# A gate and up tile's rank products in one run of four, with two block products and the sums of results moved by a tile

**Profile.** How to read it: one execution, slowest core, us unless ns; L and a number is a source line. 1 busy time by engine, 2 the same in 40 slices (tenths; PEclk the granted TensorE clock), 3 DMA queues, 4 the chain that set the end, 5 groups by cost and what they waited for, 6 DMA issues and landing times.

```text
span 3672.9 us, 45541 instructions; the slowest of 8 cores (3661.3 to 3672.9 us)
## 1 busy us (share of the span) xinstructions
PE 3592.4 (98%) x16680; PEld 1570.4 (43%) x17016; DVE 1994.8 (54%) x2808; ACT 677.7 (18%) x775; POOL 312.3 (9%) x589
## 2 busy tenths in 40 slices
PE   7999999999999999999999999999999999999998
PEld 3444444444444444444444444444444444444443
DVE  3534345334433475566656656566566565665655
ACT  2344443444410211010100100101001010010011
POOL 1000000000000000010111010110110011000100
PEclk9999999999999999999999999999999999999999
DMA  7555444444478154654565455545644556445543
GB/s 122 94 90 97 79 70 81 79 73 78 75 167 133 32 115 71 106 83 76 99 123 91 84 120 93 112 90 100 126 83 80 122 100 126 81 89 121 94 78 123
DMA packets 103607, 354.17 MB, mean 96 GB/s; under 512 B 11616, under 2 KB 12896, under 8 KB 100192
## 3 DMA queue, kind: packets, MB, share of 16 engines
q0 software_dynamic: 82448, 296.39, 46.6%
q1 hardware_dynamic: 20944, 54.85, 5.1%
HBM read 633.92 MB, written 13.63 MB: 176 GB/s over the span
## 4 chain that ended last, share of the span: by engine, by line
PE 94%; DMA 3%; issue 1%; DVE 1%; ACT 0%; SPq 0%; POOL 0%; DVEq 0%; ACTq 0%; POOLq 0%
PE P L492 36%; PE P L616 20%; PE P L423 19%; PE P L380 9%; PE P L451 4%; PE P L715 2%; DMA BIG<-bo 1%; PE P L702 1%; PE P L632 1%; DMA BIG<-xt 1%; PE P L592 1%; PE P L573 1%; DMA BIG<-wstream 1%; PE P L624 1%; PE P L475 0%
## 5 line engine op out<-in xcount | busy, mean ns | idle before, releaser
L492 PE MATMUL P<-BIG 128*128 128x512 bf16 x6030 | 1355.6, 379 | 16.4 <-DVE BIG L1012 3.3
L492 PEld LDWEIGHTS P<-BIG 128*128 128x128 bf16 x6160 | 587.2, 98 | 737.8 <-issue 56.2
L616 PE MATMUL P<-BIG 128*128 128x512 bf16 x3437 | 786.5, 379 | 5.2 <-issue 0.8
L423 PE MATMUL P<-BIG 128*128 128x512 bf16 x3136 | 687.6, 379 | 3.4
L616 PEld LDWEIGHTS P<-BIG 128*128 128x128 bf16 x3520 | 338.4, 98 | 416.8 <-issue 18.7
L423 PEld LDWEIGHTS P<-BIG 128*128 128x128 bf16 x3200 | 313.1, 98 | 377.5
L380 PE MATMUL P<-BIG 128*128 128x512 bf16 x1882 | 419.3, 383 | 30.0 <-DMA BIG<-wstream 18.5
L323 POOL DMA_DIRECT2D BIG<-wstream x340 | 180.8, 539 | 2168.7 <-PE P L577 1014.7
L1102 DVE SCALAR_TENSOR_TENSOR YS<-P,STT,YS 128x512 f32<-128x512 f32 x256 | 180.3, 746 | 255.8 <-PE P L632 255.6
L380 PEld LDWEIGHTS P<-BIG 128*128 128x128 bf16 x1920 | 188.8, 99 | 259.6 <-issue 37.3
L894 DVE TENSOR_TENSOR YS<-YS 128x1024 f32<-128x1024 f32 x40 | 49.0, 1226 | 370.0 <-ACT YS L775 370.0
(11 more groups left out here) (141 smaller groups left out, 2371.6 us busy)
## 6 DMA issues: line engine op xcount, KB each, us to landing
BIG<-wstream POOLq DMA_DIRECT2D x368, 512.0 KB, 6.9
BIG<-wstream POOLq DMA_DIRECT2D x80, 640.0 KB, 6.8
BIG<-x1t SPq DMA_DIRECT2D x56, 512.0 KB, 22.1
BIG<-wstream POOLq DMA_DIRECT2D x40, 384.0 KB, 9.2
BIG<-wstream POOLq DMA_DIRECT2D x8, 1280.0 KB, 19.1
BIG<-xt POOLq DMA_DIRECT2D x8, 1024.0 KB, 15.2
YS<-xtok SPq DMA_DIRECT2D x8, 1024.0 KB, 26.8
out<-YS SPq DMA_DIRECT2D x8, 1024.0 KB, 4.9
```

The lines of the kernel that those rows point to most:

```text
L423: mm = e.matmul(pb[:, h * H2:(h + 1) * H2], RING[:, b + k * 128:b + k * 128 + 128], UH[:, k * TW + h * H2:k * TW + (h + 1) * H2], start=(k ...
L492: mm = e.matmul(bank, w[:, k * 128:(k + 1) * 128], x[:, k * stride:k * stride + H2], start=(start and k == 0), stop=(stop and k == 7))
L616: mm = e.matmul(pb, self.bg(O_GH + k * TW + t * 128, 128), self.fslot(n)[:, (k - DK[j][0]) * H2:(k - DK[j][0] + 1) * H2], start=(k == 0), ...
```

**Timings so far.**

- time, median of 3 (range): 3673.86 us (3670.89 to 3728.04)
- the profiled execution's own time: 3674.43 us
- its span: 3672.9 us
- PE busy: 3592.4 us, 98%
- DVE busy: 1994.8 us, 54%
- ACT busy: 677.7 us, 18%
- chain that ended last: PE 94%, DMA 3%, issue 1%, DVE 1%
- largest line of the chain: L492 (the block products), 36%
- granted clock of the eight cores: 0.996 to 0.997

**Reference program.**

```python
def _fused_linear(x, W, qa, qb, scale, w):
    out = x @ W.T
    a = jnp.einsum('th,krh->tkr', x, qa)
    b = jnp.einsum('tkr,khr->tkh', a, qb)
    mix = jnp.einsum('tkh,tk->th', b, w)
    return out + scale[None, :] * mix
...
def expert(muW, gW, gqa, gqb, gs, uW, uqa, uqb, us, dW, dqa, dqb, ds, w):
    xe = x + w @ muW.T
    gate = jax.nn.silu(_fused_linear(xe, gW, gqa, gqb, gs, w))
    up = _fused_linear(xe, uW, uqa, uqb, us, w)
    return _fused_linear(gate * up, dW, dqa, dqb, ds, w)
```

**Change tried.** In an expert the products r12 of tile m-1, the one for pM7 of tile m+1, and the two for pM2 and pM4 of tile m stand behind one another at the end of tile m. For that, `m3` of the tile before and the block product for pM7 of the next tile (`m7`) move behind the block product into c, in all stages. VectorE closes a tile's banks a, c and d (`close_up`) at the start of the next tile and not at the end of its own; `c12`, `h0`, `h1` and part of `s_ops` move as well, and ScalarE's order with them.

```diff
 gate_up_pe:
             self.blk(e, b, self.sw(n, 1), self.bg(O_T2, 4096), H2, True, True).then_inc(S["pM6"], 1)
-            if m > 0:
-                self.m3(e, i, m - 1)
             if m == 0:
-...
-            e.wait_ge(S["dS"], 4 * n + 3)
-            mm = self.blk(e, c, wu, t3, t3s, True, not ex)
-            if ex:
-                if m > 0:
-                    self.r12(e, i, m - 1)
-                mm = e.matmul(c, self.bg(O_QB + m * 128, 128, 64, 128), self.bg(O_AW + H2, H2, 64, 128),
-                              start=False, stop=True)
-            mm.then_inc(S["pM7"], 1)
+                self.m7(e, i, 0)
+                if ex:
+                    self.r22(e, i, 0)
             e.wait_ge(S["aS1"], n + 1)
             mm = self.blk(e, a, wg[:, 1024:], b21, TW, True, not ex)
...
             mm = self.blk(e, c, wu[:, 1024:], self.bg(O_T4, 4096), H2, True, not ex)
+            if not ex:
+                mm.then_inc(S["pM4"], 1)
+            if m > 0:
+                self.m3(e, i, m - 1)
+            if m < KI - 1:
+                self.m7(e, i, m + 1)
             if ex:
-                mm = e.matmul(c, self.bg(O_QB + m * 128, 128, 64, 128), self.bg(O_AWN, H2, 64, 128),
-                              start=False, stop=True)
-            mm.then_inc(S["pM4"], 1)
-            if ex:
+                if m > 0:
+                    self.r12(e, i, m - 1)
+                if m < KI - 1:
+                    self.r22(e, i, m + 1)
                 e.matmul(a, self.bg(O_QB + m * 128, 128, 0, 64), self.bg(O_AW, H2, 0, 64),
                          start=False, stop=True).then_inc(S["pM2"], 1)
+                e.matmul(c, self.bg(O_QB + m * 128, 128, 64, 128), self.bg(O_AWN, H2, 64, 128),
+                         start=False, stop=True).then_inc(S["pM4"], 1)
+
+    def m7(self, e, i, m):
+...
+        e.wait_ge(S["dS"], 4 * n + 3)
+        nu = FIDX["u%d_%d" % (i, m)]
+        mm = self.blk(e, self.quad_banks(m)[2], self.fslot(nu), t3, t3s, True, not ex)
+        if not ex:
+            mm.then_inc(S["pM7"], 1)
+
+    def r22(self, e, i, m):
+        c = self.quad_banks(m)[2]
+        e.matmul(c, self.bg(O_QB + m * 128, 128, 64, 128), self.bg(O_AW + H2, H2, 64, 128),
+                 start=False, stop=True).then_inc(self.S["pM7"], 1)
 scalar_program:
+                if m > 1:
+                    self.silu1(e, n - 2, m - 2)
                 e.wait_ge(S["pM1"], n + 1)
                 if n >= 1:
                     e.wait_ge(S["dC11"], n)
                 e.activation(self.snap_m1(), a, AF.Copy).then_inc(S["aS1"], 1)
                 if m > 0:
-                    self.silu1(e, n - 1, m - 1)
-                e.wait_ge(S["dC11"], n + 1)
-                e.activation(self.bg(O_GH + m * TW, H2), a, AF.Silu).then_inc(S["aG0"], 1)
-            self.silu1(e, i * KI + KI - 1, KI - 1)
+                    self.silu0(e, n - 1, m - 1)
+            n, m = i * KI + KI - 1, KI - 1
+            self.silu1(e, n - 1, m - 1)
+            self.silu0(e, n, m)
+            self.silu1(e, n, m)
 gate_up_dve:
+            if m > 1:
+                self.c12(e, n - 2, m - 2)
+            if m > 0:
+                self.close_up(e, n - 1, m - 1)
+            if m > 1:
+                self.h1(e, n - 2, m - 2)
             e.wait_ge(S["aS1"], n + 1)
             e.wait_ge(S["pM6"], n + 1)
             e.tensor_add(U, b, SN).then_inc(S["dU2"], 1)
-            if m > 0:
-                self.h0(e, n - 1, m - 1)
-            if m < KI - 1:
-                self.s_ops(e, i, m + 1, (0, 1))
+            if m > 1:
+                e.wait_ge(S["dH1"], n - 1)
             e.wait_ge(S["pM7"], n + 1)
             e.wait_ge(S["dU2"], n + 1)
             e.tensor_add(V, c, U).then_inc(S["dV"], 1)
             if m > 0:
-                self.c12(e, n - 1, m - 1)
+                self.h0(e, n - 1, m - 1)
+                self.s_ops(e, i, m, (3,))
             if m < KI - 1:
-                self.s_ops(e, i, m + 1, (2, 3))
+                self.s_ops(e, i, m + 1, (0, 1))
             e.wait_ge(S["pM5"], n + 1)
             e.wait_ge(S["dV"], n + 1)
             e.tensor_add(U, d, U).then_inc(S["dW"], 1)
-            if m > 0:
-                self.h1(e, n - 1, m - 1)
+            if m < KI - 1:
+                self.s_ops(e, i, m + 1, (2,))
...
-            e.wait_ge(S["pM4"], n + 1)
-            e.tensor_add(c, c, V).then_inc(S["dC21"], 1)
-            e.tensor_add(V, d, V).then_inc(S["dC22"], 1)
-            e.wait_ge(S["pM2"], n + 1)
-            e.tensor_add(a, a, SN).then_inc(S["dC11"], 1)
         n, m = i * KI + KI - 1, KI - 1
+        self.c12(e, n - 1, m - 1)
+        self.close_up(e, n, m)
+        self.h1(e, n - 1, m - 1)
         self.h0(e, n, m)
         self.c12(e, n, m)
         self.h1(e, n, m)
+
+    def close_up(self, e, n, m):
+...
+        e.wait_ge(S["pM2"], n + 1)
+        e.tensor_add(a, a, self.snap_m1()).then_inc(S["dC11"], 1)
+        e.wait_ge(S["pM4"], n + 1)
+        e.tensor_add(c, c, V).then_inc(S["dC21"], 1)
+        e.tensor_add(V, d, V).then_inc(S["dC22"], 1)
```

More of the change, by code:

```diff
@@ L498, in gate_up_pe @@
         ex = i >= 2
-        b11, b21, b22 = XE, XE[:, 8 * TW:], XE[:, 8 * TW + H2:]
-        t3, t3s = (XE[:, H2:], TW) if ex else (self.bg(O_T3A, 4096), H2)
+        b11, b21 = XE, XE[:, 8 * TW:]
         for m in range(KI):
@@ L571, in gate_up_pe @@
             mm = self.blk(e, c, wu[:, 1024:], self.bg(O_T4, 4096), H2, True, not ex)
+            if not ex:
[4 more added lines that the diff above has]
+                self.m7(e, i, m + 1)
             if ex:
-                mm = e.matmul(c, self.bg(O_QB + m * 128, 128, 64, 128), self.bg(O_AWN, H2, 64, 128),
-                              start=False, stop=True)
-            mm.then_inc(S["pM4"], 1)
-            if ex:
+                if m > 0:
+                    self.r12(e, i, m - 1)
+                if m < KI - 1:
+                    self.r22(e, i, m + 1)
                 e.matmul(a, self.bg(O_QB + m * 128, 128, 0, 64), self.bg(O_AW, H2, 0, 64),
                          start=False, stop=True).then_inc(S["pM2"], 1)
+                e.matmul(c, self.bg(O_QB + m * 128, 128, 64, 128), self.bg(O_AWN, H2, 64, 128),
+                         start=False, stop=True).then_inc(S["pM4"], 1)
+    def m7(self, e, i, m):
+        S, XE = self.S, self.XE
+        n = i * KI + m
+        ex = i >= 2
+        t3, t3s = (XE[:, H2:], TW) if ex else (self.bg(O_T3A, 4096), H2)
+        if m == 0:
+            if i == 0:
+                e.wait_ge(S["dO"], 31)
+            elif i == 1:
+                e.wait_ge(S["aSS"], 1)
+            else:
+                e.wait_ge(S["dAW"], i - 1)
+                e.wait_ge(S["dQB"], i - 1)
+            e.wait_ge(S["dT3"], 1 + 8 * max(0, i - 1))
+        elif m == 1:
+            if i == 0:
+                e.wait_ge(S["aTE"], 8)
+                e.wait_ge(S["dTE"], 8)
+            else:
+                e.wait_ge(S["dY"], i * 16)
+        else:
+            e.wait_ge(S["dH0"], n - 1)
+        e.wait_ge(S["dS"], 4 * n + 3)
[7 more added lines that the diff above has]
+                 start=False, stop=True).then_inc(self.S["pM7"], 1)
     def m3(self, e, i, m):
@@ L821, in scalar_program, with silu0 @@
                          bias=st[:, 224 + t:225 + t], scale=st[:, 208 + t:209 + t]).then_inc(S["aOUT"], 1)
+    def silu0(self, e, n, m):
+        S = self.S
+        e.wait_ge(S["dC11"], n + 1)
+        e.activation(self.bg(O_GH + m * TW, H2), self.quad_banks(m)[0], AF.Silu).then_inc(S["aG0"], 1)
     def silu1(self, e, n, m):
@@ L1057, in gate_up_dve @@
         self.h1(e, n, m)
+    def close_up(self, e, n, m):
+        S = self.S
+        a, b, c, d = self.quad_banks(m)
+        V = self.snap_v(n)
+        e.wait_ge(S["pM2"], n + 1)
[3 more added lines that the diff above has]
+        e.tensor_add(V, d, V).then_inc(S["dC22"], 1)
     def h0(self, e, n, m):
```

**Effect.** Change in run time: -0.32%.

The changed kernel takes 0.9968 of the time of the one before (95% interval 0.9955 to 0.9981): its executions took 3658.6 to 3663.0 us (five, median 3660.7) beside 3670.6 to 3673.9 us (seven, median 3672.4). That is a gain of 0.3%, small but clear of the noise. The bare median of the changed kernel, 3699.98 us, holds executions in which some cores were granted a lower clock, so all other ranges and medians here, of either kernel and of the experiments, are over executions in which every core had 0.995 or more; the ratios admit somewhat more of them, hence their wide intervals.

What follows compares the result with a forecast made beforehand. The prediction took TensorE, busy 98% of the span, to bound the gate and up stages. From 3673.9 us it took 17 for joins and added 4 (3 at stage ends, 1 at stage starts): 3661 us, range 3653 to 3671.

Steps and rivals of the forecast that it cites:

- going into the 64-row form and back: In an expert tile, each visit to the 64-row products costs 0.64 us against 0.43 for two plain steps: 0.21 us transition.
- a second pair follows the first at the plain step: In an expert tile's joined run, the second 64-row pair starts 0.216 us after the first, as down's half-width products do.
- Ten joins in each of eight experts give 17 us: In the experts' gate and up stages, 80 joined pairs each save 0.21 us of transition, 17 us in all.
- The loss at the stage's end: A fourth sum ahead frees bank d later for down's late block product: 0.3 us lost in ten stages, 3 us.
- The 1 us for the stages' start: At a stage's start the next tile's block product needs the sum waiting on weights earlier: 1 us lost over all.
- every moved sum has slack inside a stage: Inside a stage, every moved VectorE sum has over half a microsecond of slack before TensorE needs it.
- The other side that was named: Pairs reload their 64 rows and do not join, each tile's sum 0.2 us late: 22 us more, 3696 us, inside 2%.

**Why the prediction was right in its time, and where its terms were off.**

The cause of the gain is the saved transition between full products and products of 64 rows. TensorE is busy 98% of the span before and after, so each step that it saves counts in full. Forecast was that going into the 64-row form and back costs 0.21 us beyond the steps of the products themselves, and that a second pair follows the first at the plain step. The tile went from 12.94 to 12.73 us, with the second pair 0.23 us behind the first. With all moves kept and only the two pairs parted again, a tile took 12.94 us and the kernel 3682.4 us, 22 more than the changed kernel's 3660.7: the moves of block products and sums did not bring the gain, they only made the join possible. The Trainium skill, "TensorEngine Tiling (Array Packing)", section "Key Properties", says that changing the tiling mode, not just the tile, drains TensorE; this trace agrees, with 0.21 us for going over and coming back.

The forecast time was 3661 us, and the executions took 3658.6 to 3663.0 us, with a median of 3660.7. So close a hit is in part luck, for the terms of the sum were off and do not cancel:

- "Ten joins in each of eight experts give 17 us" counted the transitions rightly and forgot the pairs. The first product for pM7 of tile 1 used to run beside r12 of tile 0. Shifted by a tile it finds no free partner, and the run of three that it makes in tile 0 takes two steps; so does the run of three in tile 10. A stage has 23 steps of 64-row products where it had 22, 0.22 us more. So the join gave 10 x 0.213 - 0.22 = 1.9 us a stage and 15 us over all.
- The loss at the stage's end was put at 0.3 us in each of ten stages, by counting sums at 0.6 us each. In an expert stage it measured 0.60 us (4.91 in place of 4.31 us between two groups of down products). Bank d was free about when the count said: the sums ran at 0.6 us, the first began 0.56 us after the run's start (1871.44 against 1870.88), and the last ended 3.04 us after it. But the block product started only 0.26 us after that end (1873.92 to 1874.18), and the count had left no time for this step. In the two shared stages, where down's products follow the last full product at once, the loss was 0.92 us. Over all ten it is 8 x 0.60 + 2 x 0.92 = 6.6 us, not 3. With the sum that frees bank d put first, 0.46 of the 0.60 us and all of the 0.92 us came back, and the kernel took 3656.1 us.
- The 1 us for the stages' start did not come. Its reason was that the block product of tile 1 now wants the sum of weights earlier. But that sum is also formed later in VectorE's order, behind the weights' arrival: VectorE's wait for weights fell from 23.6 to 3.2 us over the experts, and in the expert stages TensorE does not wait for that sum in either kernel. At the start of the first expert stage the change even gained 0.3 to 0.5 us: its first 24 full products took 6.16 to 6.27 us on the eight cores before and 5.79 to 5.89 after, beside 5.75 in nearly all later stages of both kernels.

Per expert stage this makes -2.13 + 0.22 + 0.60 = -1.31 us; the two traces show 241.28 to 240.00, -1.28 us, 10.2 us over eight stages. In the profiled executions seven of the eight cores took 1918.0 to 1918.2 us for the eight expert stages before, and all of them 1907.2 to 1907.3 us after, 10.8 us less. The two shared stages lose 1.8 us, so what the profiles explain is a gain of about 9 us. Measured were 10.5 us (against the 14 executions of the kernel before that were timed with the experiments) to 11.7 us (against the seven timed with the changed kernel). The remaining 1.5 to 2.7 us are not traced to a cause. In the profiled execution before, the slowest core took 1920.3 us for its expert stages, 2.3 us of stray waits that no other core had. And before the end of the first shared stage the cores differ among themselves, by 10 us in the execution before (1502.1 to 1512.2 us) and by 4 us in the one after (1503.9 to 1507.9 us). Which of this recurs was not tried. The forecast moreover started from 3673.9 us, which is 1.5 to 2.7 us above the kernel's median. From there the join and the stage's end as measured would have given 3673.9 - 15.3 + 6.6 = 3665 us; the higher start, the gain in the first expert stage and the part without a cause make up the other 4 us.

The forecast that every moved sum has slack inside a stage held: in the expert stages TensorE waits for none of them in any tile but the last. The other side that was named, pairs that do not join because each reloads its rows, did not come: the loads of the second pair began 0.01 us after the start of the first pair and took 0.1 us, under its products.

**What to carry to other kernels.**

Where TensorE is the bound, count the visits to another shape of product and not only the products: here each visit cost 0.21 us beyond its steps, and a product of half the rows cost a full step unless one on the other half ran beside it. Gather them in one run with as many on one half as on the other. Then look at the last tile of the loop by itself: the order of sums that has slack in the steady state held up the down stage by 0.60 us in the experts and by 0.92 us in the shared stages, which had nothing to gain. One sum moved there gave back 0.46 and 0.92.

**What the runs showed of the hardware.**

Weights are loaded ahead within one form of product and not across a change of form. In the changed kernel's tile the loads of the full products run ahead and end at 2061.25 us; the first load for a product of 64 rows stands at 2061.68, with that product, 0.31 us after the last full product's start, and the first load for a full product at 2062.21, 0.30 us after the last pair's start. The plain step is 0.216 us, so each of the two passages costs about 0.1 us.

Products on the two halves of the rows do not wait for one another in the order of the program. With the order r12, pM2's product (both rows 0 to 63), pM7's, pM4's (both rows 64 to 127), the third started together with the first, 0.22 us ahead of the second, and the run cost what it costs interleaved. The changed kernel shows it as well at the end of a stage, where the product for pM4, last in the program, started at 1870.88 with r12 and the one for pM2 at 1871.10. The Trainium skill, "TensorE: Matmul & The Clock Gate", section "The mechanism" of Part 3, says that matmuls start and end in the order of the program, without reordering. These starts differ by 0.22 us from that, and the measurement decides; the ends in this profile are modelled and show nothing of their order.
